# Graph layers on one core: the order of TensorE's work in the head, and of the first loads

### What does this kernel compute?

```python
h = jnp.maximum(_layernorm(x), 0.0)
u = par_u[0] * par_u[1] * (diag_u[:, None] * h[:nu] @ W_u) + h[:nu]
i = par_i[0] * par_i[1] * (diag_i[:, None] * h[nu:] @ W_i) + h[nu:]
e = jnp.concatenate([u, i], axis=0)
hh = adj @ (adj.T @ e)
x = x + _layernorm(hh) * ln_gamma + ln_beta + h
h = jnp.maximum(_layernorm(x), 0.0)
# Chebyshev terms, K = 4, bias added
T0, T1 = h, adj @ h
T2 = 2 * (adj @ T1) - T0
T3 = 2 * (adj @ T2) - T1
x = x + T0 @ weight[0] + T1 @ weight[1] + T2 @ weight[2] + T3 @ weight[3] + bias
```

### What does the change do?

TensorE turns pairs 0 and 1 without their products between the steps of octets 0 and 1, takes those products behind octet 1, and turns two whole pairs in each of octets 2 to 4: one between turning and weighing, one behind weighing. ScalarE's copies are put in the same order, with its root and square of later octets ahead of the copy of an octet. The row of factors `pd` is made right behind the first `a1`. The loads go x 0, x 1, W, block 0, x 2, block 1, x 3, x 4, blocks 2 and 3, instead of all of x, W and the blocks.

```diff
--- before.py
+++ after.py
@@ -281,11 +281,8 @@
 
         @block.sync
         def _(sp):
-            for o in range(NO):
+            def load_x(o):
                 sp.dma_start(xin[:, octet(o), :], x_v[:, octet(o), :]).then_inc(x_in[o], 16)
-
-            sp.dma_start(w_ui[:, 0, :], W_u).then_inc(w_in, 16)
-            sp.dma_start(w_ui[:, 1, :], W_i).then_inc(w_in, 16)
 
             def load_a(s):
                 J, i = divmod(s, NB)
@@ -296,8 +293,17 @@
                 slot = (RING - 1 + n) % RING
                 sp.dma_start(blkT[:, slot, :, :], scr[j, r]).then_inc(blk_in[slot], 16)
 
-            for s in range(NAT):
-                load_a(s)
+            load_x(0)
+            load_x(1)
+            sp.dma_start(w_ui[:, 0, :], W_u).then_inc(w_in, 16)
+            sp.dma_start(w_ui[:, 1, :], W_i).then_inc(w_in, 16)
+            load_a(0)
+            load_x(2)
+            load_a(1)
+            load_x(3)
+            load_x(4)
+            load_a(2)
+            load_a(3)
             sp.dma_start(wk[0:D, :, :], weight.rearrange("k i o -> i k o")).then_inc(wk_in, 16)
             sp.dma_start(wk[D:P, :, :], weight.rearrange("k i o -> i k o")).then_inc(wk_in, 16)
             for n, v in enumerate((gamma, beta, bias)):
@@ -460,26 +466,36 @@
                     act.wait_ge(strip_used, p - HA + 1)
                 a.activation(hiA[:, p % HA, :, :], aT[:, s % SLOTS, 2 * h:2 * h + 2, :], ACT.Copy).then_inc(hi_ready, 1)
 
+            def square(o):
+                act.wait_ge(xc_ready, o + 1)
+                if o:
+                    act.wait_ge(var8, o)
+                a.activation(sq8[:, :, :], xc8[:, o % 2, :, :], ACT.Square).then_inc(sq_ready, 1)
+
+            def root(o):
+                act.wait_ge(var8, o + 1)
+                a.activation(sd8[:, o % 2, :], v8[:, o % 2, :], ACT.Sqrt, bias=eps[:, :],
+                             scale=1.0 / D).then_inc(std8, 1)
+
             act.wait_ge(consts, 1)
-            for st in range(NO + 2):
-                o = st - 1
-                if 0 <= o < NO:
-                    act.wait_ge(var8, o + 1)
-                    a.activation(sd8[:, o % 2, :], v8[:, o % 2, :], ACT.Sqrt, bias=eps[:, :],
-                                 scale=1.0 / D).then_inc(std8, 1)
-                o = st
-                if o < NO:
-                    act.wait_ge(xc_ready, o + 1)
-                    if o:
-                        act.wait_ge(var8, o)
-                    a.activation(sq8[:, :, :], xc8[:, o % 2, :, :], ACT.Square).then_inc(sq_ready, 1)
-                o = st - 1
-                if 0 <= o < NO:
-                    act.wait_ge(h0_t, o + 1)
-                    if o >= 2:
-                        act.wait_ge(h0_w, o - 1)
-                    a.activation(hT[:, o % 2, :], turned_ps.rearrange("p a b -> p (a b)"), ACT.Copy).then_inc(h0_tc, 1)
-            for u in range(2 * NB):
+            square(0)
+            root(0)
+            square(1)
+            for o in range(NO):
+                if o + 1 < NO:
+                    root(o + 1)
+                if o + 2 < NO:
+                    square(o + 2)
+                act.wait_ge(h0_t, o + 1)
+                if o >= 2:
+                    act.wait_ge(h0_w, o - 1)
+                a.activation(hT[:, o % 2, :], turned_ps.rearrange("p a b -> p (a b)"), ACT.Copy).then_inc(h0_tc, 1)
+                if o < 2:
+                    turn_copy(o)
+                else:
+                    turn_copy(2 * o - 2)
+                    turn_copy(2 * o - 1)
+            for u in range(2 * NO - 2, 2 * NB):
                 turn_copy(u)
 
             def mid_act(u):
@@ -603,22 +619,22 @@
                 v.tensor_tensor(tmpw[:, :, :], w_ps.rearrange("p (m d) -> p m d", d=D),
                                 pd[:, octet(o)].unsqueeze(2).to_broadcast([P, OCT, D]), ALU.mult).then_inc(w_scaled, 1)
 
-            for st in range(NO + 2):
+            a1(0)
+            dve.wait_ge(par_in, 16 * 4)
+            v.tensor_tensor(par_p[:, :], par[:, :, 0], par[:, :, 1], ALU.mult).then_inc(par_ready, 1)
+            dve.wait_ge(par_ready, 1)
+            dve.wait_ge(pd_t, 1)
+            nu = NU // P
+            for n, t in enumerate((slice(0, nu), slice(nu, NT))):
+                v.tensor_scalar(pd[:, t], pd_row[:, t], par_p[:, n:n + 1], None, ALU.mult).then_inc(pd_ready, 1)
+            dve.wait_ge(pd_ready, 2)
+            for st in range(1, NO + 2):
                 if 0 <= st - 1 < NO:
                     a2(st - 1)
                 if st < NO:
                     a1(st)
                 if 0 <= st - 1 < NO:
                     a3(st - 1)
-                if st == 1:
-                    dve.wait_ge(par_in, 16 * 4)
-                    v.tensor_tensor(par_p[:, :], par[:, :, 0], par[:, :, 1], ALU.mult).then_inc(par_ready, 1)
-                    dve.wait_ge(par_ready, 1)
-                    dve.wait_ge(pd_t, 1)
-                    nu = NU // P
-                    for n, t in enumerate((slice(0, nu), slice(nu, NT))):
-                        v.tensor_scalar(pd[:, t], pd_row[:, t], par_p[:, n:n + 1], None, ALU.mult).then_inc(pd_ready, 1)
-                    dve.wait_ge(pd_ready, 2)
                 if 0 <= st - 2 < NO:
                     a4(st - 2)
             for o in range(NO):
@@ -761,14 +777,14 @@
         def _(pe):
             mm, tp = nc.tensor.matmul, nc.tensor.transpose
 
-            def turn_pair_a(u):
+            def turn_pair_a(u, do_turn=True, do_t=True):
                 s, h = divmod(u, 2)
                 J, i = divmod(s, NB)
                 if h == 0:
                     pe.wait_ge(nat_in[s % NAT], 16 * (s // NAT + 1))
-                if u >= 2:
+                if u >= 2 and do_turn:
                     pe.wait_ge(turned, u - 1)
-                if J == 0 and i % 2 == 0:
+                if J == 0 and i % 2 == 0 and do_t:
                     pe.wait_ge(e_ready, i // 2 + 1)
                 if i == 0 and h == 0 and J:
                     pe.wait_ge(e_ready, NO)
@@ -777,12 +793,16 @@
                 for kk in range(2):
                     k = 2 * h + kk
                     for m in range(TB):
-                        turned_tile = tp(psT[:, 2 * (u % 2) + kk, m * P:(m + 1) * P],
-                                         nat[:, s % NAT, m, k * P:(k + 1) * P], ident[:, :])
-                        last = mm(t_of[J % 2][:, k, :], nat[:, s % NAT, m, k * P:(k + 1) * P], evec[:, i * TB + m, :],
-                                  start=i == 0 and k == 0 and m == 0, stop=i == NB - 1 and k == m == TB - 1)
-                turned_tile.then_inc(transposed, 1)
-                last.then_inc(nat_used, 1)
+                        if do_turn:
+                            turned_tile = tp(psT[:, 2 * (u % 2) + kk, m * P:(m + 1) * P],
+                                             nat[:, s % NAT, m, k * P:(k + 1) * P], ident[:, :])
+                        if do_t:
+                            last = mm(t_of[J % 2][:, k, :], nat[:, s % NAT, m, k * P:(k + 1) * P], evec[:, i * TB + m, :],
+                                      start=i == 0 and k == 0 and m == 0, stop=i == NB - 1 and k == m == TB - 1)
+                if do_turn:
+                    turned_tile.then_inc(transposed, 1)
+                if do_t:
+                    last.then_inc(nat_used, 1)
 
             def products_a(p):
                 s, h = divmod(p, 2)
@@ -817,32 +837,42 @@
                     last = mm(hcb[:, i % 2, m, :], hacc[:, c:c + P], RC[:, :], start=True, stop=True)
                 last.then_inc(h_row, 1)
 
+            def h0_turn(o):
+                pe.wait_ge(h0_ready, o + 1)
+                if o:
+                    pe.wait_ge(h0_tc, o)
+                for m in range(OCT):
+                    last = tp(turned_ps[:, m // 4, m % 4 * P:(m % 4 + 1) * P], h0[:, o * OCT + m, :], ident[:, :])
+                last.then_inc(h0_t, 1)
+
+            def h0_weigh(o):
+                pe.wait_ge(h0_tc, o + 1)
+                if o:
+                    pe.wait_ge(w_scaled, o)
+                w = w_ui[:, 0 if o * OCT * P < NU else 1, :]
+                for m in range(OCT):
+                    last = mm(w_ps[:, m * D:(m + 1) * D], hT[:, o % 2, m * P:(m + 1) * P], w, start=True, stop=True)
+                last.then_inc(h0_w, 1)
+
             pe.wait_ge(consts, 2)
-            for st in range(NO + 2):
-                o = st - 1
-                if 0 <= o < NO:
-                    pe.wait_ge(h0_ready, o + 1)
-                    if o:
-                        pe.wait_ge(h0_tc, o)
-                    for m in range(OCT):
-                        last = tp(turned_ps[:, m // 4, m % 4 * P:(m % 4 + 1) * P], h0[:, o * OCT + m, :], ident[:, :])
-                    last.then_inc(h0_t, 1)
-                    if o == 0:
-                        pe.wait_ge(par_in, 16 * 4)
-                        tp(pd_row, dg_row[:, :], ident[0:NT, 0:NT]).then_inc(pd_t, 1)
-                        pe.wait_ge(w_in, 16 * 2)
```

(30 more changed lines are left out.)

### Where does the old version spend its time?

One profiled execution on the slowest core, in us unless ns is written; L12 is line 12 of the kernel. 1 busy time (PEld: TensorE's weight loads), 2 busy tenths in 40 slices (PEclk: granted clock), 3 DMA queues, 4 the chain that ended last, 5 costly groups with the idle time before them and its releaser, 6 DMA issues.

```text
span 1341.6 us, 20886 instructions
## 1 busy us (share of the span) xinstructions
PE 1285.4 (96%) x8313; PEld 1076.8 (80%) x8313; DVE 867.7 (65%) x907; ACT 862.0 (64%) x956; POOL 94.1 (7%) x110
## 2 busy tenths in 40 slices
PE   5999999999999999999998998999999999999998
PEld 5999999999999999999954666777778777777666
DVE  4214444444444444444448998888888888999997
ACT  2356665665566566656624877777767667778886
POOL 1300000000000000000001211111112100000000
PEclk9899999999999999999999899999999999999999
DMA  5599999999999999999866999999888889999993
GB/s 175 188 415 387 318 318 324 322 321 322 324 319 329 322 325 322 321 321 320 308 229 218 353 367 355 352 353 355 344 327 344 307 315 345 384 398 407 409 421 139
DMA packets 106195, 436.84 MB, mean 326 GB/s; under 512 B 14668, under 2 KB 14708, under 8 KB 66164
## 3 DMA queue, kind: packets, MB, share of 16 engines
q1 hardware_dynamic: 105360, 434.45, 89.3%
q0 software_dynamic: 384, 1.05, 0.2%
q10 hardware_dynamic: 356, 0.02, 0.0%
HBM read 328.01 MB, written 107.48 MB: 325 GB/s over the span
## 4 chain that ended last, share of the span: by engine, by line
PE 84%; DVE 7%; issue 4%; ACT 4%; DMA 0%; DVEq 0%; ACTq 0%
PE t_acc L782 20%; PE psT L780 14%; PE acc L805 7%; PE accs L884 7%; PE acc L806 6%; PE accs L887 6%; DVE loB L707 6%; PE accs L889 5%; PE accs L888 5%; PE accs L885 5%; ACT hiB L523 3%; PE acc L803 3%; PE t_acc L839 1%; PE fin L909 1%; PE hcb L817 1%
## 5 line engine op out<-in xcount | busy, mean ns | idle before, releaser
L707 DVE TENSOR_TENSOR loB<-blkT,hiB 128x1024 fp32r<-128x1024 f32 x420 | 505.6, 1263 | 58.2 <-ACT hiB L523 56.9
L782 PEld LDWEIGHTS t_acc<-evec,nat 128*128 128x128 f32 x3200 | 465.3, 196 | 16.1
L782 PE MATMUL t_acc<-evec,nat 128*128 128x64 f32 x3200 | 470.7, 250 | 0.0
L523 ACT ACTIVATE hiB<-blkT 128x1024 fp32r<-128x1024 f32 x420 | 423.8, 1055 | 48.9 <-PE accs L889 36.5
L780 PE MATMUL psT<-ident,nat 128*128 128x128 f32 x1600 | 448.5, 280 | 0.0
L633 DVE TENSOR_TENSOR loA<-aT,hiA 128x1024 fp32r<-128x1024 f32 x180 | 220.7, 1226 | 332.6 <-ACT hiA L461 332.6
L454 ACT ACTIVATE aT<-psT 128x1024 f32<-128x1024 f32 x200 | 205.1, 1026 | 259.7 <-PE psT L780 259.7
L780 PEld LDWEIGHTS psT<-ident,nat 128*128 128x128 f32 x1600 | 308.4, 193 | 8.7
L884 PE MATMUL accs<-hiB,vw 128*128 128x512 f32 x440 | 192.8, 438 | 19.1 <-DVE loB L707 18.1
L461 ACT ACTIVATE hiA<-aT 128x1024 fp32r<-128x1024 f32 x180 | 188.6, 1048 | 0.0
L885 PE MATMUL accs<-loB,vw 128*128 128x512 f32 x440 | 176.9, 402 | 0.0
(11 more groups left out here) (103 smaller groups left out, 661.6 us busy)
## 6 DMA issues: line engine op xcount, KB each, us to landing
blkT<-scr SPq DMA_DIRECT2D x210, 1024.0 KB, 6.6
nat<-in_adj SPq DMA_DIRECT2D x100, 1024.0 KB, 9.3
scr<-aT SPq DMA_DIRECT2D x100, 1024.0 KB, 10.9
xin<-in_x SPq DMA_DIRECT2D x5, 256.0 KB, 5.3
pscr<-xin SPq DMA_DIRECT2D x1, 1280.0 KB, 12.8
part<-pscr SPq DMA_DIRECT2D x1, 1280.0 KB, 9.4
result<-outacc POOLq DMA_DIRECT2D x8, 128.0 KB, 5.9
result<-outacc SPq DMA_DIRECT2D x2, 128.0 KB, 2.0
```

What stands on the lines that cost most here:

```text
L523: a.activation(hiB[:, (b + 1) % HR, :, :], blkT[:, slot, 2 * h:2 * h + 2, :], ACT.Copy).then_inc(b_hi, 1)
L707: v.tensor_tensor(loB[:, b % HR, :, :], blkT[:, slot, 2 * h:2 * h + 2, :], f32(hiB[:, (b + 1) % HR, :, :]), ALU.subtract).then_inc(b_lo, 1)
L782: last = mm(t_of[J % 2][:, k, :], nat[:, s % NAT, m, k * P:(k + 1) * P], evec[:, i * TB + m, :], start=i == 0 and k == 0 and m == 0, stop= ...
```

### What were the times without the change?

| | |
|---|---|
| median of 3 runs | 1343.27 us (1341.8 to 1344.09) |
| the profiled execution's own time | 1343.8 us |
| its span | 1341.6 us |
| PE busy | 1285.4 us (96%) |
| DVE busy | 867.7 us (65%) |
| ACT busy | 862.0 us (64%) |
| chain that ended last | PE 84%, DVE 7%, issue 4%, ACT 4% |
| HBM traffic | 325 GB/s over the span |

### What was expected?

TensorE was taken to bound the kernel; the eighth pair would be done at 48.2 instead of 63.2 us, 15 us sooner, less 3 for a wait and the later fast pace: 12 us off, 1331 us, range 1325 to 1337.

### Faster or slower?

Run time stayed within half a per cent, down by 0.39%.

After the change the kernel took 1337.17 us (median of 5 runs, 1336.19 to 1338.88) against 1343.27 us before; the ratio is 0.9961, 95% interval 0.9951 to 0.9972. The forecast was 1331 us, with 1325 to 1337 as its range: faster was right, twice as much was expected.

The account below looks back on a forecast made before the run.

Parts of the forecast that it names:

- the pace was not to be lost again near 42 us: Head: with pair transposes in the waits, TensorE stays fed and keeps the fast pace once it has come.
- TensorE bounds this part: From the first pair behind the octets TensorE is busy throughout, so what the head saves should reach the end.
- The step that failed: Head: the fast pace should come around 20 to 28 us instead of 34.6, some 8 us after the last wait.
- The sum: Head: octet 1 turned and first products done at 25.3 us, three rounds of 7.6 us, eight pairs done at 48.2.
- a wait and a later rise: Head: 3 us taken off the 15 us gain for octet 1's copy wait and the later fast pace, giving 12.
- a wait that the forecast named: Octet 1: TensorE waits 1 us for ScalarE's copy, which stands behind root and square of later octets.
- The way to slower: Whole head: short waits keep TensorE slow, rounds cost 14.2 us, eighth pair ends near 72.5, 1352 us; slower had chance 0.03.
- A sum without effect: Loads of natural blocks, later: 4.6 us a block for 2 MB at 418 GB/s, as before; no limit at first.

### Why the forecast had the sign right and the size twice too large

TensorE runs at two paces here: an octet is turned in 1.91 us and weighed in 3.67 at the slow one, in 1.04 and 2.00 us at the fast one. The forecast was 1331 us, 12 us less than before.

**The main cause of the gain.** The time fell by 6.1 us (1343.27 to 1337.17) because TensorE no longer waits in octets 3 and 4 and no longer drops to its slow pace there. This is shown: the kernel before with only that part of the change, pairs 2 to 5 put between the steps of octets 3 and 4 and ScalarE's copies moved with them, took 1337.17 us, the same as the whole change. The forecast had named this part: the pace was not to be lost again near 42 us. Before, the granted clock was 0.50 from 42 to 51 us, and the slow stretch lasted from about 41.8 to 52 us. In it a turning took 1.29 us instead of 1.04, a weighing 3.67 instead of 2.00, and nine tiles of adj were turned and multiplied in 0.53 us each instead of 0.29: 4.1 us lost. The two waits of 1.1 us, at 38.05 and 42.37 us, are 2.2 more. That makes 6.3 us, against 6.1 measured. In the trace after, and in that of the one part alone, the clock stays at 1.00 there. Whether the pace holds for want of the waits or for the dense pairs in their place was not separated. That TensorE bounds this part, and that what the head saves reaches the end, was right: the copy of pair 7 began 5.7 us sooner and the span became 5.7 us shorter.

**The step that failed.** The forecast took the fast pace to come at 20 to 28 us, since before the change it had come both times some 8 us after the last wait. In the trace after the change it came at 36.9 us, 14 us after the last wait (22.64 us) and 2 us later than before the change (near 35 us). The sum had octet 1, the products of pairs 0 and 1, octet 2 and pair 2 done at the fast pace. From the end of octet 1's turning (20.0 us) to the start of octet 2's (33.1 us) it took 13.1 us, where 5.7 had been counted; the round of octet 2 took 9.3 us instead of 7.6. So the eighth pair was turned at 57.5 us and not at 48.2. Of these 9.3 us the forecast had allowed 3 for a wait and a later rise; the other 6.3 are the difference between 1331 and 1337 us. Part of it is a cost that the forecast put at nothing, as the change adds no work: standing alone, the 16 products cost 0.43 us each, against 0.32 us behind a turn at the same slow pace, 1.8 us in all.

That trace is of one run. Three of the five runs after the change had a mean granted clock of 0.988 to 0.990, where this one had 0.995, and took 0.5 to 1.5 us less. So they spent more time at a clock of 0.50, as they would if the pace had risen early and been lost again; where, no trace shows.

**What a single change to ScalarE's order gives back.** Part of the missing 6 us is a wait that the forecast named and priced at about 1 us, but not for what goes with it in pace: ScalarE copies octets 0 and 1 behind the root and square of later octets. With the copy moved ahead of them, all else as in the change, the waits of 0.45 and 0.71 us shrank to 0.23 us in all and the kernel took 1332.55 us, 4.6 us less (its four runs, 1332.18 to 1334.05, are all below the five of the change, 1336.19 to 1338.88). Only 0.9 us of that is waiting; in its trace octet 1 ran fast from 14.3 us. The time is near the forecast, but the way to it is not the forecast's: the pace was lost again at 21.1 us, in the products of pairs 0 and 1 that stand alone, with no wait since 18.30 us, and was back only at 31.4 us.

**What the first part of the change brought.** Nothing that can be measured, neither the turning of pairs 0 and 1 ahead of their products nor the new order of the loads. With pairs 0 and 1 turned and multiplied together behind octet 1 the kernel took 1336.21 us against 1337.17, although waits of 1.72 and 2.42 us were back: turning and product alternate from 26.2 us then, and the fast pace came at 31.5 us instead of 36.9. With the loads in the old order it took 1337.38 us: the first block came 0.58 us late, and the wait of 0.45 us for the copy of octet 0 was gone in exchange.

**The way to slower** that the forecast priced, a slow pace through the whole head (1352 us), happened for octets 0 and 1 and the turning of octet 2, and not beyond: the pace rose inside pair 2.

**A sum without effect.** The forecast took 4.6 us for the 2 MB of a block at 418 GB/s; that is 5.0 us, and 4.6 us is what TensorE takes for its two pairs. The blocks loaded ahead covered the difference: from 40 to 200 us no wait of TensorE for a block is in the trace.

**The clock in the trace.** Early work does bring the fast pace: with 24 turns of the identity added from 2 to 7 us, and 24 more behind, octet 0 was turned in 1.06 us instead of 1.91 (and the pace was lost again near 16 us, after a wait of 1.88 us). The Trainium skill, page "TensorE: Matmul & The Clock Gate", section "What's actually happening", says that the throttled state is the default and activity releases it; the trace agrees. The granted clock reads 1.00 from 10 to 35 us, before and after the change, while an octet is turned in 1.91 us and not in 1.04. In all eight traces it reads 1.00 up to the first rise, whatever the pace, and 0.50 in the slow stretches of the head behind it. The same page of the Trainium skill, in "Seeing it yourself", warns against full trust in single clock events of a trace; that too agrees.

**What stays open.** Why the fast pace comes when it does. Two kernels with the same order of work up to octet 1, and no wait in it up to the rise, turned fast at 14.3 us and at 22.5 us. Extra turns between the products that stood alone gave one run of 1331.43 us and three near 1335.1 us, and only the first has a trace.

### What carries over to other kernels?

Read the pace of TensorE from the durations of one instruction (here the turning of an octet, 1.91 or 1.04 us) stretch by stretch, and not from the clock column alone. Count a gap of TensorE together with the pace around it: a copy moved ahead of other work took away 0.9 us of waiting and gave 4.6 us, though what sets the pace was not found. Filling gaps paid here with whole pairs, turning and product in turn (6.1 us); pairs split so that their small products stood alone brought nothing, and in one trace the pace was lost among such products. Ahead of a copy that TensorE waits for, no work for a later tile should stand on the copying engine. A trace shows one run: look at the mean granted clock of the others before taking it for all of them.

### What did the runs show of the hardware that was not expected?

- The clock of TensorE fell to half with the engine busy since 18.30 us: 0.56 from 21 to 22 us and 0.50 behind it, in a stretch of 128x64 float32 products with as many weight loads as matmuls (7 and 7 in that microsecond; 0.43 us for each product when slow). This was with ScalarE's copy moved ahead.
- The same product costs 0.32 us instead of 0.43 us, both at the slow pace, when the turning of the same tile stands ahead of it. So splitting two pairs makes their 16 products 6.9 us (26.24 to 33.12 us) instead of 16 x 0.32 = 5.1 us. (After the change, at the slow pace, a turn began at 35.89 us, its product at 36.11 us and the next turn at 36.43 us: 36.43 - 36.11 = 0.32.)
- The granted clock of the trace reads 1.00 ahead of its first rise even where the work goes at half pace (an octet turned in 1.91 us, 128 x 128 tiles at 0.21 us each instead of 0.11).
- Four runs of one kernel on one chip fell into 1331.43 us and 1335.05 to 1335.21 us, where the four of its nearest relative, on another chip, lay within 1332.18 to 1334.05 us. No trace of a slower one is at hand, so the cause isn't known.
